# Two 64-row tiles for the mix and the transposes, four product buffers, and a later softmax in an attention kernel over field pairs

## The edit

The mix and the transposes use the upper and the lower 64 rows of TensorE's array as two tiles, each with 64 moving columns that go to a PSUM bank of their own, in place of the whole array with 128 columns. The rows of a chunk are 16 in a row of the batch, and a step takes 4 neighbours, so that a block holds 4 samples `q` and the index `r` runs over blocks. The last field's transpose becomes one transpose in place of a matmul with the identity. The products have four buffers. The half-size `w_rows` has no room for the tower's first-layer share, which is staged in `xt` and `ao` at the start. `find_max` and `exp` of a tile move from the fourth step of the first chunk after it to the first step of the second, `fold` from the first step of that chunk to the second. TensorE's inner loop over pairs of chunks is unrolled. In the tail the late mixes alternate between `scores` and two banks of `raw`.

```diff
-        x_turn = [sb(f"x_turn{i}", [P, Q, D]) for i in range(2)]
-        x_turn_last = [sb(f"x_turn_last{i}", [P, D]) for i in range(2)]
-        x_mix = [sb(f"x_mix{i}", [P, Q, D]) for i in range(2)]
+        x_turn = [sb(f"x_turn{i}", [P, R, D]) for i in range(2)]
+        x_turn_last = [sb(f"x_turn_last{i}", [ROWS, D]) for i in range(2)]
+        x_mix = [sb(f"x_mix{i}", [P, R, D]) for i in range(2)]
...
-        products = [sb(f"products{i}", [P, STEP_COLS]) for i in range(2)]
+        products = [sb(f"products{i}", [P, STEP_COLS]) for i in range(R)]
...
-        w_rows = sb("w_rows", [P, 2, Q * CHUNKS, P])
+        w_rows = sb("w_rows", [P, 2, R * CHUNKS, ROWS])
...
+        def by_pair(banks, bank, r):
+
+            return banks[:, bank, :].rearrange("p (a x) -> p a x", a=PER_ROWS)[:, :, FM * r:FM * (r + 1)]
...
+        def late_home(u):
+
+            return (scores, 0) if u % 2 else (raw, 4)
...
-                    act.wait_ge(raw_ready, WAVES * (s + 2) + w + 1)
+                    act.wait_ge(raw_ready, WAVES * (s + R) + w + 1)
...
-                        if softmax and k == 0 and j == 3:
+                        if softmax and k == 1 and j == 0:
                             exp(t - 1)
...
-                        multiply(STEPS * t + m, m, parity, j % 2)
+                        multiply(STEPS * t + m, m, parity, j)
...
-                        if softmax and k == 0 and j == 3:
+                        if softmax and k == 1 and j == 0:
                             find_max(t - 1)
...
-                        if softmax and k == 1 and j == 0:
+                        if softmax and k == 1 and j == 1:
                             fold(t - 1)
...
-            pe.sem_inc(raw_ready, 2 * WAVES)
+            pe.sem_inc(raw_ready, R * WAVES)
...
-                for q in range(Q):
-                    pe.transpose(raw[:, 2 * TURN_SLOT, P * q:P * (q + 1)], x_turn[k][:, q, :], ident[:])
-                pe.matmul(raw[:, 2 * TURN_SLOT + 1, 0:Q * R], x_turn_last[k][:], ident[:, 0:Q * R],
-                          start=True, stop=True).then_inc(turned, 1)
+                pe.sem_inc(turns_begun, 1)
+                for r in range(R):
+                    for h in range(2):
+                        rows = slice(ROWS * h, ROWS * (h + 1))
+                        pe.transpose(by_pair(raw, 2 * TURN_SLOT + h, r), x_turn[k][rows, r, :], ident[rows, rows])
+                pe.transpose(raw[:, 2 * TURN_SLOT, R * FM:R * FM + ROWS], x_turn_last[k][:], ident[0:ROWS, 0:ROWS]
+                             ).then_inc(turned, 1)
...
-                for q in range(Q):
-                    last = pe.matmul(raw[:, bank, P * q:P * (q + 1)], x_mix[k][:, q, :],
-                                     w_rows[:, parity, bass.ds(Q * c + q, 1), :].rearrange(
-                                         "p one n -> p (one n)"), start=True, stop=True)
+                for r in range(R):
+                    for h in range(2):
+                        rows = slice(ROWS * h, ROWS * (h + 1))
+                        last = pe.matmul(by_pair(bank[0], bank[1] + h, r), x_mix[k][rows, r, :],
+                                         w_rows[rows, parity, CHUNKS * r + c, :], start=True, stop=True)
...
-                                             products[j % 2][:, at:at + HALF], start=True, stop=True)
+                                             products[j][:, at:at + HALF], start=True, stop=True)
...
-                with pe.Fori(TURN_AHEAD // 2, CHUNKS // 2) as pair:
+                for pair in range(TURN_AHEAD // 2, CHUNKS // 2):
```

More of the change, by code:

```diff
@@ L66 @@
 HIGH_STEPS = 3 * R // 2
+ROWS = P // 2
+PER_ROWS = Q // 2
 SLOTS = 2 * PAIRED
@@ L207, in build @@
         h2 = products[0][:, 0:L2 * BLOCK].rearrange("p (c n) -> p c n", n=BLOCK)
-        l1_made = w_rows[:].rearrange("p a qc n -> p (a qc n)")
+        staged = [xt[:, 1].rearrange("p b f -> p (b f)"), ao[:]]
+        STAGED = 3 * L1 * BLOCK
         x_b_flat = x_b[:].rearrange("p f d -> p (f d)")
@@ L240, in build @@
         turned = sem("turned")
+        turns_begun = sem("turns_begun")
         last_zeroed = sem("last_zeroed")
@@ L265, in build, with by_row @@
         y_stored = sem("y_stored")
+        def by_row(banks, first):
+            return banks[:, first:first + 2, :].rearrange("p h (a x) -> p (h a) x", a=PER_ROWS)[:, :, 0:R * FM]
+        def by_pair(banks, bank, r):
+            return banks[:, bank, :].rearrange("p (a x) -> p a x", a=PER_ROWS)[:, :, FM * r:FM * (r + 1)]
+        def late_home(u):
+            return (scores, 0) if u % 2 else (raw, 4)
         skew_write = skewed[:, 0:F * (FX + 1)].rearrange("p (i w) -> p w i", w=FX + 1)
@@ L293, in chunk_rows @@
                 return x_dram[bass.ds(t, 1)].rearrange(
-                    "one (q c r) f d -> (one c) (r f) q d", q=Q, r=R)[bass.ds(c, 1)].rearrange(
-                    "one p q d -> (one p) q d")
+                    "one (c r q) f d -> (one c) (q f) r d", q=Q, r=R)[bass.ds(c, 1)].rearrange(
+                    "one p r d -> (one p) r d")
             def load_turn(v, t, c, k):
@@ L301, in load_turn @@
                 sp.dma_start(x_turn_last[k][0:Q * R], x_last_dram[bass.ds(t, 1)].rearrange(
-                    "one (q c r) d -> (one c) q r d", q=Q, r=R)[bass.ds(c, 1)].rearrange(
-                    "one q r d -> (one q) r d")).then_inc(turn_loaded[k], 16)
+                    "one (c b) d -> (one c) b d", b=Q * R)[bass.ds(c, 1)].rearrange("one b d -> (one b) d")
+                    ).then_inc(turn_loaded[k], 16)
             def load_mix(u, t, c, k):
@@ L316, in turn_weights @@
                 positive(sp, mix_ready, 2 + CHUNKS * max(t - 1, 0) if type(t) is int else 2 + CHUNKS * (t - 1))
-                for r in range(R):
-                    sp.dma_start(w_rows[FM * r:FM * (r + 1), parity, :, FM * r:FM * (r + 1)],
-                                 w_dram[bass.ds(t, 1)].rearrange("one (r cq) i k -> r i (one cq) k", r=R)[r]
+                for q in range(Q):
+                    at = FM * (q % PER_ROWS)
+                    sp.dma_start(w_rows[FM * q:FM * (q + 1), parity, :, at:at + FM],
+                                 w_dram[bass.ds(t, 1)].rearrange("one (rc q) i k -> q i (one rc) k", q=Q)[q]
                                  ).then_inc(w_loaded, 16)
@@ L340, in _ @@
             sp.wait_ge(l1_kept, BLOCKS * L1)
-            sp.dma_start(l1_dram, l1_made).then_inc(l1_stored, 16)
+            sp.dma_start(l1_dram[:, 0:STAGED], staged[0][:, 0:STAGED]).then_inc(l1_stored, 16)
+            sp.dma_start(l1_dram[:, STAGED:], staged[1]).then_inc(l1_stored, 16)
             def load_l1(blk):
@@ L366, in tile @@
                     sp.wait_ge(w_rows_zeroed, 1)
+                    sp.wait_ge(l1_stored, 2 * 16)
                 if type(t) is not int or t > 0:
@@ L408, in _ @@
                 pool.memset(x_turn_last[k][:], 0.0).then_inc(last_zeroed, 1)
-            pool.wait_ge(l1_stored, 16)
             pool.memset(w_rows[:], 0.0).then_inc(w_rows_zeroed, 1)
@@ L447, in copy_mix @@
                 act.wait_ge(mix_ready, u + 3)
-                act.activation(mixed[k][:].rearrange("p q r f -> p (q r f)"), raw[:, 2 * MIX_SLOT, :], ACT.Copy
+                act.activation(mixed[k][:].rearrange("p q r f -> p q (r f)"), by_row(raw, 2 * MIX_SLOT), ACT.Copy
                                ).then_inc(mix_copied, 1)
@@ L459, in chunk_of_xt @@
             def chunk_of_xt(parity, c):
-                return xt[:, parity].rearrange("p (q c r) f -> p c q r f", q=Q, r=R)[:, bass.ds(c, 1)].rearrange(
+                return xt[:, parity].rearrange("p (c r q) f -> p c q r f", q=Q, r=R)[:, bass.ds(c, 1)].rearrange(
                     "p one q r f -> p (one q) r f")
@@ L468, in keep_turned @@
                 at = chunk_of_xt(parity, c)
-                fields = raw[:, 2 * TURN_SLOT, :].rearrange("p (q r f) -> p q r f", q=Q, f=FM)
+                fields = by_row(raw, 2 * TURN_SLOT).rearrange("p q (r f) -> p q r f", f=FM)
+                last = raw[:, 2 * TURN_SLOT, R * FM:R * FM + Q * R]
                 act.activation(at[:, :, :, F:FX], fields[:, :, :, 0:SHIFTS], ACT.Copy)
-                act.activation(at[:, :, :, FM],
-                               raw[:, 2 * TURN_SLOT + 1, 0:Q * R].rearrange("p (q r) -> p q r", q=Q), ACT.Copy)
+                act.activation(at[:, :, :, FM], last.rearrange("p (r q) -> p q r", q=Q), ACT.Copy)
                 act.activation(at[:, :, :, 0:FM], fields, ACT.Copy).then_inc(kept, 1)
@@ L491, in tile @@
                 two_chunks(t, parity, 2, 0, mixes[1], turns[0])
+                if type(t) is int and t == 0:
+                    act.wait_ge(l1_stored, 2 * 16)
                 with act.Fori(TURN_AHEAD, CHUNKS - 1, 2) as c:
@@ L557, in _ @@
                 dve.wait_ge(l1_product, n + 1)
-                dve.tensor_scalar(l1_made[:, n * BLOCK:(n + 1) * BLOCK], raw[:, 4 + n % 2, 0:BLOCK],
+                at = n * BLOCK % STAGED
```

(29 more changed lines are left out.)

## What the kernel has to compute

```python
e = jnp.stack([tbl_0[ids[:, 0]], ..., tbl_32[ids[:, 32]]], axis=1)   # (2048, 33, 128)
row, col = np.triu_indices(33, k=1)
inner = x[:, row] * x[:, col]                                        # (2048, 528, 128)
fm = relu(jnp.einsum('bpd,ad->bpa', inner, attn_W) + attn_b)
scores = jnp.einsum('ba,bpa->bp', gnn_feature, fm)
attn = softmax(scores, axis=1)
attn_output = jnp.einsum('bp,bpd->bd', attn, inner) * 100.0
h = jnp.concatenate([gnn_feature, attn_output, gnn_feature], axis=1)
h = jnp.maximum(h @ W_top1 + b_top1, 0.0)
h = jnp.maximum(h @ W_top2 + b_top2, 0.0)
y = h @ W_top3
```

## Baseline

| what | value |
|---|---|
| median of three executions | 2438.34 us |
| profiled execution, own time | 2434.67 us |
| profiled execution, span | 2432.8 us |
| granted TensorE clock, mean | 0.994 |
| PE busy | 2372.0 us (98%) |
| PEld (weight loads) busy | 1422.4 us (58%) |
| VectorE busy | 2151.2 us (88%) |
| ScalarE busy | 1741.7 us (72%) |
| GpSimd busy | 1049.0 us (43%) |
| chain that ended last | PE 89%, of which the hidden layer (L726) 68% |
| DMA | 167.77 MB, mean 69 GB/s |

### Profiler output for the unedited kernel

One profiled execution on the slowest core, in us unless ns is written; L12 is line 12 of the kernel. 1 busy time (PEld: TensorE's weight loads), 2 busy tenths in 40 slices (PEclk: granted clock), 3 DMA queues, 4 the chain that ended last, 5 costly groups with the idle time before them and its releaser, 6 DMA issues.

```text
span 2432.8 us, 96549 instructions
## 1 busy us (share of the span) xinstructions
PE 2372.0 (98%) x38866; PEld 1422.4 (58%) x38866; DVE 2151.2 (88%) x2078; ACT 1741.7 (72%) x2603; POOL 1049.0 (43%) x538
## 2 busy tenths in 40 slices
PE   6979999999999999999999999999999999999999
PEld 3545665656566565656656566565656656565654
DVE  4969999899999999898998999989999999989984
ACT  2757777777777777777777777777777777777763
POOL 5878828073461816438081542808345181000000
PEclk8989999999999999999999999999999999999999
DMA  5123222131322313123121312213122231211103
GB/s 181 47 72 101 59 75 74 46 95 41 95 59 70 79 32 108 47 74 80 63 74 45 100 52 74 73 51 91 40 96 58 71 79 31 85 34 62 41 14 87
DMA packets 234936, 167.77 MB, mean 69 GB/s; under 512 B 84850, under 2 KB 216434, under 8 KB 233970
## 3 DMA queue, kind: packets, MB, share of 16 engines
q1 hardware_dynamic: 217714, 128.50, 17.6%
q0 software_dynamic: 16896, 34.64, 5.8%
HBM read 115.88 MB, written 47.19 MB: 67 GB/s over the span
## 4 chain that ended last, share of the span: by engine, by line
PE 89%; POOL 4%; DVE 3%; issue 3%; ACT 1%; DMA 0%; DVEq 0%; SPq 0%; ACTq 0%; POOLq 0%
PE raw L726 68%; PE scores L738 10%; PE raw L703 6%; POOL x_b L394 4%; PE raw L694 2%; DVE products L570 2%; PE raw L834 1%; DVE high L588 1%; PE raw L695 1%; PE raw L830 1%; ACT high L439 0%; DVE folded L608 0%; PE raw L839 0%; DVE sign_col L580 0%; PE scores L746 0%
## 5 line engine op out<-in xcount | busy, mean ns | idle before, releaser
L726 PE MATMUL raw<-products,attn_wt 128*32 128x264 f32 x32768 | 1855.2, 386 | 24.8 <-DVE products L570 20.9
L726 PEld LDWEIGHTS raw<-products,attn_wt 128*32 128x32 f32 x32768 | 1064.6, 110 | 792.2 <-ACT high L439 20.1
L394 POOL DMA_INDIRECT x_b<-in_tbl,ids_sb x528 | 1039.6, 1969 | 951.9 <-DMA ids_sb<-in_ids 795.6
L570 DVE TENSOR_TENSOR products<-xt 128x2112 f32 (+1 forms) x512 | 1205.2, 2354 | 181.7 <-PE raw L726 176.9
L439 ACT ACTIVATE high<-raw,g_shift,g_size 128x528 f32<-128x528 f32 x1024 | 810.5, 792 | 287.7 <-PE raw L726 274.3
L439 ACT ACTIVATE low<-raw,bias 128x528 f32<-128x528 f32 x1024 | 718.0, 701 | 280.0 <-PE raw L726 272.5
L588 DVE SCALAR_TENSOR_TENSOR high<-low,g_low,high 128x528 f32<-128x528 f32 x1024 | 738.9, 763 | 3.6 <-ACT high L439 2.9
L738 PE MATMUL scores<-high,sign_col 128*32 128x264 f32 x4096 | 256.1, 391 | 1.9 <-DVE high L588 1.9
L738 PEld LDWEIGHTS scores<-high,sign_col 128*32 128x32 f32 x4096 | 120.8, 110 | 81.4 <-issue 7.3
L703 PEld LDWEIGHTS raw<-w_rows,x_mix 128*128 128x128 f32 x1024 | 124.2, 191 | 53.9 <-issue 39.4
L703 PE MATMUL raw<-w_rows,x_mix 128*128 128x128 f32 (+1 forms) x1024 | 146.8, 287 | 0.0
(11 more groups left out here) (55 smaller groups left out, 267.6 us busy)
## 6 DMA issues: line engine op xcount, KB each, us to landing
x_mix<-x_scratch SPq DMA_DIRECT2D x128, 256.0 KB, 2.9
x_turn<-x_scratch SPq DMA_DIRECT2D x120, 256.0 KB
x_scratch<-x_b SPq DMA_DIRECT2D x32, 896.0 KB, 4.3
x_b<-in_tbl,ids_sb POOLq DMA_INDIRECT x528, 4.5
weights_scratch<-folded SPq DMA_DIRECT2D x16, 512.0 KB
w_rows<-weights_scratch SPq DMA_DIRECT2D x64, 128.0 KB
x_scratch<-x_b SPq DMA_DIRECT2D x16, 256.0 KB, 6.2
layer_scratch<-w_rows SPq DMA_DIRECT2D x1, 4096.0 KB, 11.4
```

What stands on the lines that cost most here:

```text
L394: pool.indirect_dma_start(x_b[:, f, :], None, tables[f], bass.IndirectOffsetOnAxis(ap=ids_sb[:, f:f + 1], axis=0)).then_inc(gathered[part] ...
L570: dve.tensor_tensor(products[parity][:].rearrange("p (q s i) -> p q s i", q=Q, i=F), left, right, ALU.mult).then_inc(products_ready, 1)
L726: last = pe.matmul(raw[UNITS * q:UNITS * (q + 1), at_ring + c, 0:HALF], attn_wt[:, UNITS * w:UNITS * (w + 1)], products[j % 2][:, at:at + ...
```

## A guess before measuring

The prediction took TensorE to bound the loop. Mix -14 us, transposes with last field -13 us and waits for products -18 us summed to -45 us, about 2394 us, with a range of 2345 to 2440 us.

## On the chip

The kernel now needs 2.3% less time.

| what | before | after |
|---|---|---|
| median | 2438.51 us (4 runs, 2434.81 to 2439.37) | 2382.33 us (4 runs, 2375.94 to 2384.79) |
| ratio, 95% interval | | 0.9768 [0.9747, 0.979] |
| profiled execution, own time | 2434.67 us | 2384.79 us |

A forecast was written before the change was run, and what follows sets the result against it.

The forecast's parts named there:

- TensorE sets the end, and only the mix and the transposes in each chunk change: Loop: TensorE bounds it, a chunk lasting 17.81 us; only mix, transposes and last field change, hidden layer and scores stay.
- The mix from 0.99 to 0.88 us, -14 us: Mix in each chunk: eight loads deep at 0.11 us if both tiles load at once, over 128 chunks -14 us.
- The transposes and the last field from 0.66 to 0.55 us, -13 us: Turn in each chunk: four loads deep and one for the last field, over 120 chunks -13 us.
- The waits for products, -18 us: TensorE's 20.9 us of waits for VectorE's products should nearly go, through four buffers and the softmax's move: -18 us.
- Start and tail counted as nothing: Outside the chunk terms: the unrolled loop, the staging and the tail were counted as nothing.
- The rival that the loads of the two tiles run one after the other: Mix and turn: loads in sequence, mix +0.77 us 128 times, turn +0.33 us 120 times, ending at about 2559 us.
- The other rival, that two tiles halve everything: Row tiles: if loads do not set the pace and two tiles halve everything, it ends near 2330 us.

## Looking back

### Why the prediction was right, and where it was not

The time was forecast as 2394 us, by 45 us less; it is 2382.33 us, 56 us less by the medians and 50 us by the two profiles. The main cause is that TensorE bounds the loop (98% busy, before and after), and the mix and the transposes between the hidden-layer steps became shorter when the two 64-row halves of its array worked at the same time. With the row tiles, the new staging, the unrolled loop and the new tail, but two buffers and the softmax in its old place, the kernel takes 2387.39 us in place of 2436.95. Of that, the stretch of fourteen tiles between the second tile and the last goes from 2023.0 to 1988.8 us, about what 0.31 us in each of 112 chunks gives, and 14.6 us are gained ahead of it, at the start. The second cause is the later place of the softmax, which took 16.3 us of waits out of the loop. That the gain hangs on the two tiles running side by side is shown by issuing the upper tile's blocks first and then the lower's: the same work took 2435.92 us in one execution, with 1.79 us a chunk for the mix and the transposes in place of 1.34.

That the total came so near is in part luck: the mix gave 8 us less than forecast, the transposes 18 us more, and the start and the tail took 5 us that the forecast had at nothing.

- **TensorE sets the end, and only the mix and the transposes in each chunk change: right.** The chunk went from 17.81 to 17.50 us, the hidden layer kept 1853 us.
- **The mix from 0.99 to 0.88 us, -14 us: right in kind, mis-sized.** It takes 0.94 us, about -6 us. That the moving columns do not set its pace holds: with the whole array and half the moving columns the mix still took 1.03 us. That it is the load of 128 stationary columns fits all rows, and no run tells it from another fixed time of a pair. The Trainium skill, "TensorE: Matmul & The Clock Gate", section "LDWEIGHTS", has the load's time go by its columns at P / 1.2, an estimate of 107 ns for 128 columns; the mix's loads, about 0.11 us apart, agree.
- **The transposes and the last field from 0.66 to 0.55 us, -13 us: the step that failed most.** They take 0.40 us, about -31 us. The prediction took the 0.11 us of a transpose with 128 moving columns for the pace of its load, and kept it for half the columns. Eight 64-row transposes, each with a load of 128 columns, take 0.25 us, 0.063 us for a pair, so the load does not hold a transpose to 0.11 us; that figure of the Trainium skill's section "LDWEIGHTS" does not fit these rows either. With the tiles issued one after the other, the loads of one tile's transposes were 0.06 us apart as well, so a 64-row transpose takes half the time of a whole one by itself, and the two tiles at once make a pair cost no more than one. Whether the halved moving columns or the halved rows make it shorter was not tried.
- **The waits for products, -18 us: the size was right (16.3 us), the reason given first was wrong.** Of the 20.9 us that the prediction read, 4.6 stand at the start and stayed. The prediction gave the gain to the lead of four buffers, with the softmax's move beside it. With two buffers and the late softmax there are no waits for products in the loop, and with four buffers and the softmax in its old place there are 15.1 us of them. The later place does it: in the old place VectorE has to stand still for the tile's last scores, which TensorE is just making, 10.4 us in the loop of the kernel before and 39.5 us with four buffers, and that takes its lead away whatever the number of buffers; two steps later the products are 1.1 us late.
- **Start and tail counted as nothing: wrong in its parts.** Together they took 5 us more in the profiled execution. Staging the tower's first-layer share in other buffers lets GpSimd clear `w_rows` without waiting for a store, which took 12.8 us of its time before, and its gathers of the second tile start at 52.6 us in place of 65.9. With two buffers TensorE's wait for the last field of that tile went from 14.4 to 1.1 us or none. In the kernel as changed, with four buffers, there are 20 gathers between 65 and 120 us in place of 27, the wait is 14.2 us, and the gain is gone. Why the gathers are slower stays open: VectorE is busy nearly alike there (50.77 us beside 50.07), and the kernel with four buffers and half of the mix left out waited only 1.4 us. The granted clock shows the price of the wait as well. From 140 to 160 us, behind it, the mean is 0.77 in the kernel after, a mixture of the two levels of 1.2 and 2.4 GHz. It is 0.87 in the kernel before, which waits there too, and 1.00, all at 2.4 GHz, with two buffers and the new staging.

The rival that the loads of the two tiles run one after the other, which would have ended at 2559 us, is ruled out: the mix got shorter, and even with the tiles issued one after the other their loads lie among each other. The other rival, that two tiles halve everything, is wrong for the mix (0.99 to 0.94 us) and nearly right for the transposes (0.44 to 0.25 us). Of the whole change, the four buffers are the part that does not pay: with two buffers and all else kept the kernel takes 2374.79 us (ratio 0.9749 [0.9733, 0.9765], beside 0.9768 [0.9747, 0.979]); these two intervals overlap. In the loop itself four buffers brought 6.5 us with the later softmax; what they cost lies at the start. With the softmax in its old place the 2398.39 us with four buffers and the 2387.39 us with two are clear of noise.

### What to carry to other kernels

When the work between two long stretches of matmuls uses block-diagonal operands, split it over row tiles and issue the tiles in turn: the gain is in the overlap, and the order of issue is worth as much as the split. Before adding buffers to take a wait away, ask whether the extra work that causes the wait can be moved to where its engine has slack; here that alone did it. More buffers can also cost time in another place (here 11 us, with gathers that came later at the start): look at the first tiles of the trace, where nothing has a lead yet.

### What was not expected of the hardware

- The two row tiles are not kept in program order with each other: transposes of one tile started while mix matmuls of the other, issued ahead of them, were still to come (with the tiles issued one after the other, a transpose at 1198.49 us, mix matmuls at 1198.59 to 1198.82 us).
- A float32 transpose's weight load is faster than a float32 matmul's: the record of a 64x128 load lasts 140 ns beside 188 ns (medians), and a pair of transposes takes 0.063 us beside 0.117 us for a pair of mix instructions (0.94 us for eight).
- A GpSimd gather into SBUF takes 0.94 us while VectorE stands and up to 3.66 us beside a busy one; in the same 55 us there were 20 gathers in the kernel after and 27 with two product buffers, though VectorE was busy 50.77 and 50.07 us.
- Taking half of the mix's instructions away gave a kernel with a 3.3 us standstill of TensorE in each pass of the loop, which the other kernels here do not have; its cause is open.
